# Segment sums that follow the gathers by four batches, with five buffers of split terms, in the edge layer of a graph network

### What is the reference?

```python
def _L2_gnn_ref(h, e, W1, b1, W2, b2, W3, b3, edge_index):
    src, dst = (edge_index[0], edge_index[1])
    msg_input = jnp.concatenate([h[src], e], axis=-1)
    hidden = jax.nn.relu(msg_input @ W1 + b1)
    messages = hidden @ W2 + b2
    agg = jax.ops.segment_sum(messages, dst, num_segments=h.shape[0])
    h_new = jax.nn.relu(jnp.concatenate([h, agg], axis=-1) @ W3 + b3)
    return h_new
...
x = _layernorm(x + _L2_gnn_ref(x, edge_attr_64, ..., edge_index), axis=-1)
```

### Which lines change?

`LAG = 4` replaces the two batches between gather and segment sum. The split terms get two more buffers, cut from another scratch tensor (`k.bench`), so `ring` is 5. The node work of TensorE and ScalarE is keyed on `n - LAG`, and that of VectorE moves back by one block. VectorE takes `add(d, 3)` ahead of `finish(d - 1)`, and both `pick_half` behind it.

```diff
+LAG = 4
...
-        parts = [piece(3 * most // 2).bitcast(BF16).rearrange("p (s f) -> p s f", f=PARTS) for _ in range(3)]
+        parts = [piece(3 * most // 2) for _ in range(3)]
...
+        parts += [corner(3 * most // 2) for _ in range(LAG - 2)]
+        parts = [part.bitcast(BF16).rearrange("p (s f) -> p s f", f=PARTS) for part in parts]
+        ring = len(parts)
...
-        term = lambda n, m: parts[n % 3][:, 0:width(n) // D, m * D:(m + 1) * D]
+        term = lambda n, m: parts[n % ring][:, 0:width(n) // D, m * D:(m + 1) * D]
...
                     add(d, 1 + half)
+                add(d, 3)
                 if d > 0:
                     finish(d - 1)
-                if d + 1 < NT:
-                    pick_half(d + 1, 0)
-                add(d, 3)
-                if d + 1 < NT:
-                    pick_half(d + 1, 1)
-                if d >= CT:
-                    work.vector(dve, d // CT - 1, d % CT)
+                for half in range(2):
+                    if d + 1 < NT:
+                        pick_half(d + 1, half)
+                if d > CT:
+                    work.vector(dve, (d - 1) // CT - 1, (d - 1) % CT)
             finish(NT - 1)
+            work.vector(dve, NCH - 2, CT - 1)
...
-                after(act, segmented, n - 2)
+                after(act, segmented, n - ring + 1)
...
-            for n in range(batches):
-                rectify(n)
-                if n > 0:
+            for n in range(batches + LAG):
+                if n < batches:
+                    rectify(n)
+                if 0 < n <= batches:
                     middles(n - 1)
-                c, m = divmod(n, CT * n_batch)
+                c, m = divmod(n - LAG, CT * n_batch)
...
-            for n in range(batches + 2):
+            for n in range(batches + LAG):
                 if n < batches:
                     gather(n)
-                if n >= 2:
-                    segment(n - 2)
-                c, m = divmod(n, CT * n_batch)
-                if 0 < c and n < batches:
+                if n >= LAG:
+                    segment(n - LAG)
+                c, m = divmod(n - LAG, CT * n_batch)
+                if c > 0:
                     for at in slots_of(m):
                         work.tensor(pe, c - 1, at, both_rows, summed)
```

More of the change, by code:

```diff
@@ L1917, in _ @@
                         work.scalar(act, c - 1, at)
-            middles(batches - 1)
             for at in range(CHUNK_BATCHES):
@@ L1952, in segment @@
                 for q in range(lo, hi):
-                    mm = pe.matmul(out, pick[d % 2][:, :, 1 + SPILLS + q], parts[n % 3][:, q - lo, :],
+                    mm = pe.matmul(out, pick[d % 2][:, :, 1 + SPILLS + q], parts[n % ring][:, q - lo, :],
                                    start=False, stop=False)
                 if last:
-                    mm = pe.matmul(out, pick[d % 2][:, :, 0], parts[n % 3][:, hi - lo, :], start=False, stop=True)
+                    mm = pe.matmul(out, pick[d % 2][:, :, 0], parts[n % ring][:, hi - lo, :], start=False, stop=True)
                 mm.then_inc(segmented, 1)
             pe.wait_ge(spill_step, 6)
-            for n in range(batches + 2):
+            for n in range(batches + LAG):
                 if n < batches:
                     gather(n)
-                if n >= 2:
-                    segment(n - 2)
-                c, m = divmod(n, CT * n_batch)
-                if 0 < c and n < batches:
+                if n >= LAG:
+                    segment(n - LAG)
+                c, m = divmod(n - LAG, CT * n_batch)
+                if c > 0:
                     for at in slots_of(m):
```

### Where does the old version spend its time?

How to read it: one execution, slowest core, us unless ns; L and a number is a source line. 1 busy time by engine, 2 the same in 40 slices (tenths; PEclk the granted TensorE clock), 3 DMA queues, 4 the chain that set the end, 5 groups by cost and what they waited for, 6 DMA issues and landing times. The chain is left out here.

```text
span 7038.5 us, 233488 instructions
## 1 busy us (share of the span) xinstructions
PE 5006.6 (71%) x94208; PEld 3856.2 (55%) x94208; DVE 4296.5 (61%) x10013; ACT 3266.9 (46%) x5108; POOL 4008.2 (57%) x4704
## 2 busy tenths in 40 slices
PE   1666666657776628887788885666666669998988
PEld 0444344445555526666566664555555557776766
DVE  4888888855555474544555544555565556666655
ACT  0111111144554436666556553444444457876766
POOL 2777777767777757777877774555555530000000
PEclk9666666678888869999899996777777779999999
DMA  4444444423333324444344433333333323333333
GB/s 95 158 150 156 156 155 152 141 102 123 135 127 127 117 81 153 157 151 148 126 141 141 141 130 108 124 112 124 119 119 117 123 90 133 143 134 123 131 119 103
DMA packets 465502, 913.10 MB, mean 130 GB/s; under 512 B 253697, under 2 KB 256961, under 8 KB 464598
## 3 DMA queue, kind: packets, MB, share of 16 engines
q1 hardware_dynamic: 307876, 776.11, 32.4%
q10 hardware_dynamic: 102994, 68.66, 3.0%
q0 software_dynamic: 53728, 55.00, 2.4%
HBM read 682.61 MB, written 209.77 MB: 127 GB/s over the span
## 5 line engine op out<-in xcount | busy, mean ns | idle before, releaser
L1629 ACT CAST room<-c_ps_rows 128x768 bf16<-128x768 f32 (+1 forms) x3080 | 2333.0, 803 | 1379.4 <-PE c_ps_rows L1657 1330.9
L1510 POOL DMA_INDIRECT attr_cells<-bench,edge_at x1661 | 2046.0, 1232 | 524.3 <-issue 524.3
L1657 PE MATMUL c_ps_rows<-yw_nm,room 128*32 128x192 bf16 (+1 forms) x49000 | 1515.9, 260 | 833.0 <-DVE room L1533 739.8
L1657 PEld LDWEIGHTS c_ps_rows<-yw_nm,room 128*32 128x32 bf16 x49000 | 1008.5, 100 | 1177.5 <-DVE room L1533 567.0
L1679 PE MATMUL c_ps_sum<-room 128*128 128x192 bf16 (+1 forms) x12250 | 1533.6, 265 | 11.1 <-issue 6.8
L1679 PEld LDWEIGHTS c_ps_sum<-room 128*128 128x128 bf16 x12250 | 1186.0, 148 | 269.0 <-issue 265.6
L1536 DVE TENSOR_TENSOR room<-bench 128x3584 bf16<-128x3584 bf16 x490 | 988.1, 2017 | 0.0
L1533 DVE TENSOR_SCALAR room<-room,lane 128x3200 bf16<-128x3200 bf16 x490 | 528.2, 1078 | 432.3 <-DMA room<-cell_src_rows 338.4
L1791 POOL TENSOR_TENSOR yw_nm<-yw_nm,room 128x448 f32<-128x448 f32 (+1 forms) x392 | 414.3, 1057 | 590.6 <-ACT room L1904 590.3
L516 POOL TENSOR_TENSOR yw_nm<-yw_nm 128x102 bf16<-128x102 bf16 x1900 | 703.6, 409 | 0.0
L1568 DVE TENSOR_REDUCE bench<-c_ps_sum 128x64 f32<-128x192 f32 x490 | 173.3, 354 | 818.9 <-PE c_ps_sum L1679 813.4
(11 more groups left out here) (337 smaller groups left out, 6203.3 us busy)
## 6 DMA issues: line engine op xcount, KB each, us to landing
room<-cell_src_rows SPq DMA_DIRECT2D x490, 800.0 KB, 5.8
attr_cells<-h_nm SPq DMA_DIRECT2D x98, 832.0 KB, 4.7
yw_nm<-attr_cells SPq DMA_DIRECT2D x98, 832.0 KB, 4.5
room<-cell_dst_rows SPq DMA_DIRECT2D x98, 800.0 KB, 4.3
h_nm<-in_attr SPq DMA_DIRECT2D x208, 256.0 KB, 2.7
attr_edges<-h_nm ACTq DMA_DIRECT2D x208, 256.0 KB, 2.6
bench<-attr_edges SPq DMA_DIRECT2D x208, 256.0 KB
attr_cells<-bench,edge_at POOLq DMA_INDIRECT x1661
```

The lines of the kernel that those rows point to most:

```text
L1510: pool.indirect_dma_start(k.attr_cells[:, :], bass.IndirectOffsetOnAxis(ap=k.edge_at[:, at_tile:at_tile + 1].bitcast(I32), axis=0), attr[n ...
L1629: act.copy(got[m % 4][:, 0:BATCH * wide].rearrange("p (a c) -> p a c", a=2), ps_rows[m % 2][:, :].rearrange("p (a c) -> p a c", a=2)[:, :, ...
L1657: mm = pe.matmul(ps_rows[m % 2][c * CELL:(c + 1) * CELL, at:at + wide], hot[d % 2][:, cell * CELL:(cell + 1) * CELL], k.parts3[:, cell, 0: ...
```

### How fast was the old version?

| | us |
|---|---|
| median of 3 runs | 7030.04 (7025.91 to 7031.34) |
| profiled execution, own time | 7040.37 |
| profiled execution, span | 7038.5 |
| edge layer: first to last start of the segment sums of L1953 | 4282.0 to 5690.8 |
| busy over the span: TensorE / VectorE / ScalarE / GpSimd | 5006.6 / 4296.5 / 3266.9 / 4008.2 |

### What was predicted before the run?

A loop of waits shared by two batches made most of 3.64 us a batch; with lag four the fullest engine would set about 2.85. So 0.79 us x 392 batches = 310 us come off: 6720 us, range 6590 to 6850.

### What happened to the run time?

New time over old: 0.9702, so faster.

The kernel takes 6816.51 us (median of 4 runs, 6805.85 to 6828.57) against 7027.98 us before: a ratio of 0.9702, 95% interval 0.9682 to 0.9722, or 211 us less. The prediction was 6720 us, with a range of 6590 to 6850.

The account below looks back on a forecast made before the run.

Parts of the forecast that it names:

- loop of waits: Edge layer: segment(n-2) holds back gather(n+1), then add, relu, cast, remainder, lowest, segment; shared by two batches, most of 3.64 us.
- The sum of 5.9 us: Edge-layer loop of waits: gather 1.19, add 0.57, GpSimd 1.06 and 1.12, segment 0.95, ScalarE twice 0.50 us.
- The loop is about 7 us: Edge layer: 5.9 us plus the passing of semaphores; shared by four batches, under 2 us each, it stops binding.
- The fullest engine then sets the pace: Edge layer with the lag of four: VectorE and GpSimd slow each other; estimated 2.6 us a batch on VectorE.
- bring the pace to 2.85 us: Edge layer: VectorE's wait for the last segment sum in finish, instruction gaps and node work raise 2.6 to about 2.85 us.
- Work is neither added nor removed: Whole change: 0.79 us x 392 batches = 310 us come off, with no work added or removed.
- The strongest way to the other side: TensorE's node work and VectorE's new order stall the adds, contention eats the rest: about 7050 us; slower had chance 0.03.

### Why was the prediction right in its direction and range, and too hopeful in its size?

The main cause of the 211 us is the lag itself: the segment sums follow the gathers by four batches and no longer by two. With the lag alone put back to two the kernel took 7141 us instead of 6817; with a lag of two and all five buffers 7150 us. So TensorE's order, by which an early segment sum held back the next gather, made the loop of waits.

- *A loop of waits from gather to segment sum, shared by two batches, sets the pace of 3.64 us.* Right. GpSimd's idle time in the layer fell from 578 to 205 us. The sum of 5.9 us was a little short: two smaller groups of the segment sum's matmuls, 36.8 and 26.6 us in 330 batches, make that sum 1.15 us instead of 0.95, and relu and cast are 0.55 and 0.54 us instead of 0.50 each.
- *The loop is about 7 us, so shared by four batches it is under 2 us and no longer binds.* Right in that it no longer binds at four: GpSimd pauses there at only five places in a chunk of 28 batches. But 7 us is too short. With the segment sums three batches behind the gathers, where 7 us would give 2.3 us a batch and bind no longer, the kernel still took 6905 us, 88 us more than with four. In a block of that kernel the loop took 9.0 us, 3.0 us a batch; its two GpSimd instructions, beside VectorE's builds of one-hot matrices, took 3.6 us of it instead of 2.2.
- *The fullest engine then sets the pace, and I took it to be VectorE, at 2.6 us a batch.* This step failed. It is GpSimd: the lengths of its two instructions add up to 2.61 us a batch, while VectorE is busy 0.77 x 3.10 = 2.4. That the figure of 2.6 fits is luck, as it was estimated for the other engine. I had seen that the two slow each other and put the cost on VectorE alone. On GpSimd it is 0.43 us a batch: over the layer its busy time grew from 835 to 992 us, which gave back 157 us of the 373 us of idle time that went. 373 - 157 = 216 us, against 211 us measured. With VectorE's one-hot builds left out GpSimd's busy time falls to 761 us and the kernel takes 6623 us.
- *Waits in finish (VectorE's reduction of the block before), gaps and node work (the dense product and norm of the chunk of seven blocks before) bring the pace to 2.85 us.* It is 3.10: this term, 0.25 us, was mis-sized. GpSimd's pauses are 205/392 = 0.52 us a batch; the 0.27 us more are 106 us in 392 batches, and the time came out 97 us above 6720. The pauses stand in five of 28 batches, four of them at the node work, the fifth at VectorE's copy of the chunk's columns. The first chunk, which has neither beside it, took 75.4 us for its 28 batches, 2.69 us each; the chunks behind it 86.6 us on average, 3.09 each. With TensorE's and ScalarE's node work two batches earlier the pauses fall to 120 us, and the kernel takes 6762 us.
- *Work is neither added nor removed.* The same instructions run, but GpSimd's took longer.
- *The strongest way to the other side: the new order on VectorE and contention eat the gain.* Both are real, and not enough. At a lag of two the rest of the change costs 105 us against the kernel before, some 60 us of it by the new order.

The Trainium skill, "SBUF — State Buffer", section "Who interferes with whom", says that GpSimd shares its SBUF ports with VectorE, and that a VectorE instruction with two SBUF inputs contends with a GpSimd instruction that reads SBUF, as does one in a mode that uses both ports. The trace agrees: GpSimd's subtraction of 0.92 us takes 1.78 us beside picks (one of the two kinds of one-hot builds), which have two SBUF inputs, while VectorE's add, which reads one input from PSUM, stays at 0.56 us (0.57 before). Beside the other kind of build, which has one SBUF input, subtractions were long too (448 columns took 1.80 us at 5006.95 us, 1.03 us alone); in which mode that build ran, no run shows.

### What carries over to other kernels?

When no engine is full, write out the loop of waits and count how many batches share it. Here two more buffers alone gave nothing (7150 us), while lags of two, three and four batches, with three, four and five buffers, gave 7141, 6905 and 6817 us. Then take the lengths in the loop, and the busy time of the next engine to bind, from when the neighbours are busy too, not from the mean in a stage that stands idle: here GpSimd went from 2.18 to 2.61 us a batch. Work that comes once in many batches weighs more when the loop no longer binds: a chunk with node work took 7.5 us longer than the first, which has none, before the change (101.4 against 93.9 us), and 11.2 us longer after it (86.6 against 75.4). So place it anew after the lag is changed.

### What did the runs show of the hardware?

GpSimd's subtractions of 384 columns in the edge layer after came in two groups: 195 took about 0.92 us, and 196 took longer, most of them about 1.77 us. 183 of the long ones overlapped a one-hot build on VectorE, and the other 13 VectorE's norm; 175 of the short ones met no build. The pick grew too, from a mean of 1.19 us between 4460 and 5660 us before to 1.54 us between 4460 and 5460 us after. The lengths fit one engine waiting while the other finishes (an estimate): a pick that met no GpSimd instruction took 1.08 us, at 4973.04 us of the kernel after; a pick from 5010.46 and a subtraction of 0.92 us behind it would end at 5012.46, and the subtraction in the trace ended at 5012.36.

After TensorE had stood still ahead of the node work, 48 gather matmuls took 1.51 us; with TensorE in steady work they took 0.88 us (both in the kernel after). The granted clock over the first was 0.50 of full speed, the level of 1.2 GHz, and over the second 1.00, 2.4 GHz. Between 4974 and 4978 us TensorE had no matmul; from 4978.2 to 4988 us the clock was 0.50 to 0.51, the product of the chunk included, and from 4988 to 4993 us 1.00. Over the 400 us from 4860 us the granted clock was 0.77 in the kernel before and 0.82 after, with TensorE busy 258 and 283 us, and 0.86 with the one-hot builds left out (322 us); but with a lag of three it was 0.76 (271 us). The gather matmuls took 261 ns in the mean before and 246 after; what that gave of the gain was not measured by itself.

The kernel after, at 5012 us in steady work (start, length):

```profile
5012.62 0.88 PE L1939 MATMUL e_ps_rows<-h_nm,room 128*32 128x64 f32 x48
```
